# Six banks for the logits, one for the transpositions, key sums from SBUF, and another order within a step

## The chip, the cores and the metric

The kernel runs on one core of a Trainium2 chip. The time is the time on the device in microseconds, the median of several runs. Five engines work side by side, each through its own queue in order: TensorE (PE) multiplies matrices, VectorE (DVE), ScalarE (ACT) and GpSimd (POOL) work on rows of numbers, and SyncE (SP) starts DMAs. They wait for each other through semaphores. TensorE writes its results to PSUM, eight banks of 512 columns of 32 bits; everything else lies in SBUF.

## What is computed

A transformer layer with modulated layer norms. The part that matters here is its attention: 16 heads whose logits and probabilities are mixed with each other through small weights that depend on the token (`i` runs over two ranks).

```python
def _cross_head_proj(inputs, qw1, qw2, kw1, kw2, qdd, kdd):
    h_q = jnp.einsum('bnts,btin->btsi', inputs, qw1)
    out = inputs + jnp.einsum('btsi,btin->bnts', h_q, qw2)
    h_k = jnp.einsum('bnts,bsin->btsi', inputs, kw1)
    out = out + jnp.einsum('btsi,bsin->bnts', h_k, kw2)
    out = out + inputs * jnp.transpose(qdd, (0, 2, 1))[:, :, :, None]
    return out + inputs * jnp.transpose(kdd, (0, 2, 1))[:, :, None, :]
...
logits = jnp.einsum('bnth,bnsh->bnts', q, k)
logits = _cross_head_proj(logits, pre_qw1, pre_qw2, pre_kw1, pre_kw2, pre_qdd, pre_kdd)
logits = jnp.where(mask, logits, jnp.finfo(jnp.float32).min)
probs = jax.nn.softmax(logits, axis=-1)
probs = _cross_head_proj(probs, post_qw1, post_qw2, post_kw1, post_kw2, post_qdd, post_kdd)
o = jnp.einsum('bnts,bnsh->bnth', probs, v)
```

There are 2 batches of 512 tokens and 256 features. After the attention follows a mixture of 8 experts with a shared expert. All of it is in 32-bit floating point.

## The kernel before, in words

The attention runs once per batch `b`. The 512 tokens are four tiles of 128, the 16 heads four groups `g` of four heads `j`. A step `u` is one pair of a group and a tile `t` of queries (`t = u % 4`), so there are 16 steps (`STEPS`) and 64 heads to work off; `h` counts them. A query tile t sees 128 (t+1) keys, so a step's logits have 128 to 512 columns.

For each head of a step: ScalarE seeds a logits bank with a first term (`seed`, L633) and writes a second one to SBUF (`term`, into ZT, L639). TensorE adds the scores (`scores`, L1219) of all four heads, then head by head the terms of the keys (`key_terms`, L1232; their weights are diagonals DG that GpSimd makes, L466), and last a product with an identity that adds a large number above the diagonal, the causal mask (L1233). The sign of the logits is turned, so that the mask is a large positive number and the row's minimum is taken. VectorE adds bank and term and takes the minimum (`logits`, L888, into XH), ScalarE exponentiates (`exponential`, L648), VectorE inverts the row sums (L898), and GpSimd makes weights from the inverse (`sum_weights`: w1r, L475, and the diagonal matrices RD, L478). One step later VectorE adds the head to two sums over heads (`query_sums`, L908, into Hp). Four steps later (`T_LAG`) a tile of keys s is transposed: TensorE multiplies XH by RD (`transposes`, L1242) into bank 4 or 5, ScalarE copies it to PTS (`transposed`, L654), VectorE adds it from the bank to two more sums (`key_sums`, L919, into Hk). Five steps later (`V_LAG`) TensorE multiplies the copies with the values (`values`, L1254) into bank 6. When a group's last tile is through, ScalarE copies bank 6, TensorE transposes it (L1262) and VectorE reads it (`own_outputs`, L928).

The order on each engine is written by hand, in a loop over u and j that is the same on every engine. On TensorE a step starts with values and scores, then per head transposes and key terms; a transposition waits until the key sums two heads back have read its bank. The scores read QCg and KCg, copies of a group's rows that SyncE's DMAs make (L378), between which it also starts the loads of the first four experts' weights. Behind the loop GpSimd makes value factors (L486) and TensorE the products of the sums (L1290 and on).

## Time and profile before

| | before |
|---|---|
| time, median of 3 runs | 726.21 us (725.02 to 726.56) |
| the profiled execution | 725.29 us, span 723.6 us |
| busy: PE, VectorE, ScalarE, GpSimd | 571.2, 488.6, 341.9, 180.3 us |
| step loop of batch 0, of batch 1 | about 103 to 308 us, 374 to 577 us |
| TensorE's clock over the span | 0.931 of full speed |

The busy shares are means over stages with different limits: in a stretch in which two engines wait for each other in turn, neither is full. A row of the timeline gives start and duration in microseconds, and in square brackets how long the engine had been idle before it and what ended that. "x2" are two instructions in a row, and consecutive ones overlap a little, so that a pair's duration is less than twice one instruction's.

### The profile page before, as it was taken

To read this page: it belongs to the slowest core of one execution; us is meant where nothing else is said; L and a number is where in the kernel's file an instruction comes from. 1 tells how busy PE (TensorE), PEld (TensorE's weight loads), DVE (VectorE), ACT (ScalarE), POOL (GpSimd) and SP (SyncE) were. 2 spreads that over 40 slices of the span, in tenths; PEclk is the share of its full clock that TensorE was granted. 3 is DMA by queue.
4 is the path that set the end of the run, shared out by engine and by line. 5 is a ranking of instruction groups with operands and counts; after the bars stand their busy time and mean duration, and the time that the engine had idled before them with its cause. 6 is when DMAs were issued, how large, how long until landed. Compare 5 with 4: busy or idle time off the path is not lost.

```text
span 723.6 us, 11503 instructions
## 1 busy us (share of the span) xinstructions
PE 571.2 (79%) x3790; PEld 443.6 (61%) x3790; DVE 488.6 (68%) x1269; ACT 341.9 (47%) x879; POOL 180.3 (25%) x290
## 2 busy tenths in 40 slices
PE   3999987879688696687986888788696686879990
PEld 1787756758577574465855767567584474645650
DVE  4454854797978979654756788788979645753334
ACT  2455637776676663220638667486652311222330
POOL 1001423323233224000424332323224000351104
PEclk9899998999999997889899999899997899599996
DMA  8100000000000000000010202002000050021213
GB/s 302 50 2 0 18 13 1 29 2 30 1 1 30 0 3 0 1 1 0 30 44 2 73 1 75 0 1 74 1 1 1 22 196 1 0 87 47 85 52 123
DMA packets 20219, 25.45 MB, mean 35 GB/s; under 512 B 3041, under 2 KB 16097, under 8 KB 20161
## 3 DMA queue, kind: packets, MB, share of 16 engines
q1 hardware_dynamic: 18672, 20.66, 8.3%
q0 software_dynamic: 1488, 4.07, 1.8%
q8 instruction: 31, 0.51, 0.3%
q14 instruction: 28, 0.22, 0.1%
HBM read 14.49 MB, written 6.03 MB: 28 GB/s over the span
## 4 chain that ended last, share of the span: by engine, by line
issue 34%; PE 31%; POOL 16%; DVE 11%; ACT 4%; DMA 2%; SPq 1%; POOLq 0%; DVEq 0%; ACTq 0%
POOL DG L466 7%; PE bank L1391 4%; PE bank L1302 3%; PE bank L1307 3%; PE bank L1111 2%; POOL RD L478 2%; DVE late L919 2%; PE bank L1407 2%; PE bank L1168 2%; PE bank L1120 2%; PE bank L1242 2%; POOL w1r L475 2%; DVE early L908 1%; PE bank L1179 1%; PE bank L1190 1%
## 5 line engine op out<-in xcount | busy, mean ns | idle before, releaser
L919 DVE SCALAR_TENSOR_TENSOR late<-bank,W,late 128x512 f32<-128x512 f32 (+3 forms) x256 | 128.8, 544 | 14.4 <-ACT PT L654 8.7
L1232 PE MATMUL bank<-DG,HK 128*128 128x128 f32 x1024 | 136.1, 282 | 0.0
L1232 PEld LDWEIGHTS bank<-DG,HK 128*128 128x128 f32 x1024 | 127.2, 197 | 4.2 <-issue 3.6
L475 POOL TENSOR_TENSOR w1r<-W,rsum 128x4 f32<-128x4 f32 x64 | 13.0, 202 | 260.0 <-DVE rsum L898 260.0
L633 ACT ACTIVATE bank<-HQ,W 128x128 f32<-128x128 f32 (+3 forms) x128 | 65.0, 512 | 19.5 <-PE bank L1206 19.5
L908 DVE SCALAR_TENSOR_TENSOR early<-big,w1r,early 128x128 f32<-128x128 f32 (+3 forms) x128 | 65.5, 553 | 0.0
L466 POOL TENSOR_TENSOR DG<-ident,W 128x512 f32<-128x512 f32 x56 | 61.7, 1125 | 7.9 <-DVE big L832 7.9
L1254 PE MATMUL bank<-PT,VK 128*32 128x512 f32 (+3 forms) x128 | 26.0, 487 | 42.6 <-ACT big L654 23.1
L888 DVE CUSTOM_DVE_ANT_0 X<-bank,hT 128x128 f32<-128x128 f32 (+3 forms) x32 | 15.7, 491 | 59.5 <-PE bank L1233 51.0
L648 ACT ACTIVATE big<-big,rowmin 128x128 f32<-128x128 f32 (+3 forms) x64 | 35.8, 559 | 31.1 <-DVE rowmin L888 31.1
L654 ACT ACTIVATE PT<-bank 128x512 f32<-128x512 f32 (+3 forms) x64 | 27.3, 426 | 35.0 <-PE bank L1242 34.2
L648 ACT ACTIVATE X<-X,rowmin 128x128 f32<-128x128 f32 (+3 forms) x32 | 18.0, 562 | 46.8 <-DVE rowmin L888 46.7
L1219 PE MATMUL bank<-KCg,QCg 32*128 32x128 f32 (+3 forms) x256 | 27.5, 499 | 15.4 <-ACT bank L633 12.0
L908 DVE SCALAR_TENSOR_TENSOR early<-X,w1r,early 128x128 f32<-128x128 f32 (+3 forms) x64 | 39.5, 657 | 0.0
L1232 PE MATMUL bank<-big,HK 128*128 128x128 f32 x256 | 39.0, 275 | 0.0
L451 POOL COPY late<-big 128x256 f32<-128x256 f32 x8 | 5.0, 619 | 135.3 <-issue 64.7
L1242 PE MATMUL bank<-RD,big 128*128 128x128 f32 x96 | 19.3, 313 | 23.9 <-DVE late L919 23.9
L654 ACT ACTIVATE big<-bank 128x512 f32<-128x512 f32 (+3 forms) x64 | 26.9, 420 | 20.6 <-PE bank L1242 20.6
L1040 DVE SCALAR_TENSOR_TENSOR Y<-Y,bank 128x256 f32<-128x256 f32 x23 | 9.7, 420 | 39.1 <-ACT Y L711 39.1
L1254 PEld LDWEIGHTS bank<-PT,VK 128*32 128x32 f32 x128 | 4.8, 111 | 49.7 <-ACT big L654 26.9
L1232 PEld LDWEIGHTS bank<-big,HK 128*128 128x128 f32 x256 | 33.7, 192 | 0.0
L908 DVE SCALAR_TENSOR_TENSOR early<-late,w1r,early 128x128 f32<-128x128 f32 (+3 forms) x64 | 33.2, 559 | 0.0
(238 smaller groups left out, 1358.9 us busy)
## 6 DMA issues: line engine op xcount, KB each, us to landing
QCg<-QC SPq DMA_DIRECT2D x8, 256.0 KB, 2.2
KCg<-KC SPq DMA_DIRECT2D x8, 256.0 KB, 2.4
big<-in_gate_w SPq DMA_DIRECT2D x8, 256.0 KB, 2.8
big<-in_up_w SPq DMA_DIRECT2D x8, 256.0 KB, 3.0
big<-in_down_w SPq DMA_DIRECT2D x8, 256.0 KB, 3.9
slots_in<-late SPq DMA_DIRECT2D x1, 1920.0 KB, 11.7
DG<-slots_in POOLq DMA_DIRECT2D x15, 128.0 KB, 2.3
slots_out<-PT SPq DMA_DIRECT2D x15, 128.0 KB, 1.9
```

The costliest lines, as they stand in the source:

```text
L466: pool.tensor_tensor(DG[:, p, s, :, :, :] if s > 0 else DG0[g % 2][:, p, :, :, :], bc(bc(ident[:, :], 1, 2), 1, R), bc(w2, 3, P), ALU.mult ...
L475: pool.tensor_tensor(w1r[:, t, :, js], weights_of(b * TI + t)[:, 2, 0:2, heads], bc(rsum[:, t, js], 1, R), ALU.mult).then_inc(w1r_ready, 1)
L633: act.activation(logit_bank(4 * b * STEPS + h)[:, 0:P * (t + 1)], HQ[:, 0, TRI[t]:TRI[t + 1]], ACT.Copy, scale=weight(b * TI + t, 0, 2, 4 ...
L648: act.activation(x, x, ACT.Exp, bias=rowmin[:, t, j:j + 1], scale=-1.0, accum_out=rowsum[:, t, j:j + 1]).then_inc(exp_done, 1)
L654: act.activation(PTS[j][:, 0:P * (TI - s)], bank[4 + j % 2][:, 0:P * (TI - s)], ACT.Copy).then_inc(pt_ready, 1)
L908: ins = dve.scalar_tensor_tensor(hp, XH[j][:, TRI[t]:TRI[t + 1]], w1r[:, t, r, j:j + 1], hp, ALU.mult, ALU.add)
L919: ins = dve.scalar_tensor_tensor(hk, bank[4 + j % 2][:, 0:P * (TI - s)], weight(b * TI + s, 3, r, 4 * g + j), hk, ALU.mult, ALU.add)
L1219: pe.matmul(logit_bank(4 * U + j)[:, 0:P * (t + 1)], QCg[row:row + 32, P * t:P * (t + 1)], KCg[row:row + 32, 0:P * (t + 1)], start=False, ...
L1232: pe.matmul(bk[:, s * P:(s + 1) * P], HK[:, r, off:off + P], dg[:, r, :], start=False, stop=False, skip_group_check=True)
L1242: mm = pe.matmul(bank[4 + j % 2][:, (t - s) * P:(t - s + 1) * P], XH[j][:, TRI[t] + s * P:TRI[t] + (s + 1) * P], RD_T[t][j // 2][:, j % 2, ...
L1254: mm = pe.matmul(bank[6][32 * j:32 * j + 32, P * s:T], VK[:, s, 4 * g + j, :, :].rearrange("p u h -> p (u h)"), PTS[j][:, 0:P * (TI - s)], ...
L1391: mm = pe.matmul(bank[n % 2][:, :], src[:, c, :], w[:, c, :], start=(c == 0), stop=(c == KT - 1))
```

## The change

The logits get a sixth bank, bank 5, and the transpositions keep bank 4 alone. VectorE's key sums read ScalarE's copy in SBUF instead of the bank; there are six copies in turn. TensorE's transposition of a head waits for the copy of the head before. ScalarE copies a head's transposition one head earlier in its order, ahead of an exponential. TensorE multiplies the values after the second head of a step, and the scores of the next step at the end of a step. The mask's product on TensorE is gone; GpSimd puts the mask into the second term with an affine select of its 128 diagonal columns, and VectorE's logits wait for that. The scores read QC and KC directly, without the copies by DMA. VectorE reads a group's own outputs at the start of a step. The experts' early weights are loaded in one go, and the late ones also wait for the last sums.

```diff
@@ buffers, banks
-        QCg = sb("QCg", [P, T])
-        KCg = sb("KCg", [P, T])
...
-        PTS = [PT[:, 0, :], PT[:, 1, :], spare(T), spare(T)]
+        PTS = [PT[:, 0, :], PT[:, 1, :], spare(T), spare(T), spare(T), sb("PT5", [P, T])[:, :]]
...
-        LOGIT_BANKS = (0, 1, 2, 3, 7)
+        LOGIT_BANKS = (0, 1, 2, 3, 5, 7)
...
@@ SyncE
-            for b in range(B):
-                sp.wait_ge(stack_act, (b + 1) * 4 * TI)
-                for g in range(G):
-                    load_rows(b, g)
-                    if b == B - 1:
-                        sp.wait_ge(hk_mm, B * 8)
-                        sp.wait_ge(hk_copied, B * 8)
-                        sp.wait_ge(vk_ready, NT)
-                        load_expert(big[:, g * EW:(g + 1) * EW], gate_w[g], up_w[g], down_w[g], d_gu)
+            sp.wait_ge(hk_mm, B * 8)
+            sp.wait_ge(hk_copied, B * 8)
+            sp.wait_ge(vk_ready, NT)
+            for e in range(EARLY):
+                load_expert(big[:, e * EW:(e + 1) * EW], gate_w[e], up_w[e], down_w[e], d_gu)
 
             sp.wait_ge(own_mm, B * G)
+            sp.wait_ge(hp_added, 4 * B * STEPS)
+            sp.wait_ge(hk_added, 4 * B * STEPS)
@@ GpSimd
+                def masked_term(h):
+
+                    t, g = at(h // 4)
+                    pool.wait_ge(term_ready, 4 * b * STEPS + h + 1)
+                    z = ZT[h % 4][:, P * t:P * (t + 1)]
+                    pool.affine_select(out=z, in_=z, compare_op=ALU.is_ge, fill=MASKED, base=0, pattern=[[-1, P]], channel_multiplier=1).then_inc(masked_ready, 1)
...
+                for h in range(4):
+                    masked_term(h)
                 for u in range(STEPS + 1):
                     t, g = at(u)
                     if u >= 1:
                         sum_weights(u - 1, 1)
-                    if u < STEPS and (t < TI - 1 or g + 1 < G):
-                        for p in range(2):
-                            diagonals(*((g, p, t + 1) if t < TI - 1 else (g + 1, p, 0)))
-                    if u < STEPS:
-                        sum_weights(u, 0)
+                    for j in range(4):
+                        if j < 2 and u < STEPS and (t < TI - 1 or g + 1 < G):
+                            diagonals(*((g, j, t + 1) if t < TI - 1 else (g + 1, j, 0)))
+                        if j == 3 and u < STEPS:
+                            sum_weights(u, 0)
+                        if u + 1 < STEPS:
+                            masked_term(4 * u + 4 + j)
@@ ScalarE
+                def transposed(h):
+
+                    s = h // 4 % TI
+                    n = 4 * b * STEPS + h
+                    act.wait_ge(pt_mm, n + 1)
+                    after(act, hk_added, n - 5)
+                    after(act, pv_mm, (n - 6) // 4 + 1)
+                    act.activation(PTS[n % 6][:, 0:P * (TI - s)], bank[4][:, 0:P * (TI - s)], ACT.Copy).then_inc(pt_ready, 1)
...
-                        if 0 <= u - T_LAG < STEPS:
-                            transposed(u - T_LAG, j)
+                        h = 4 * u + j
+                        if 0 <= h + 1 - 4 * T_LAG < 4 * STEPS:
+                            transposed(h + 1 - 4 * T_LAG)
                         if u < STEPS:
                             exponential(u, j)
...
+                        if j == 1 and u >= V_LAG and (u - V_LAG) % TI == TI - 1:
+                            own_copied((u - V_LAG) // TI)
@@ VectorE
-                    dve.wait_ge(term_ready, h + 1)
+                    dve.wait_ge(masked_ready, h + 1)
...
-                        ins = dve.scalar_tensor_tensor(hk, bank[4 + j % 2][:, 0:P * (TI - s)], weight(b * TI + s, 3, r, 4 * g + j), hk, ALU.mult, ALU.add)
+                        ins = dve.scalar_tensor_tensor(hk, PTS[h % 6][:, 0:P * (TI - s)], weight(b * TI + s, 3, r, 4 * g + j), hk, ALU.mult, ALU.add)
...
-                for u in range(STEPS + V_LAG):
+                for u in range(STEPS + V_LAG + 1):
+                    if u > V_LAG and (u - V_LAG) % TI == 0:
+                        own_outputs((u - V_LAG) // TI - 1)
@@ TensorE
-                    if t == 0:
-                        pe.wait_ge(d_rows, 32 * (b * G + g + 1))
...
-                    pe.matmul(bk[:, t * P:(t + 1) * P], ident_b[:, :], mask_b[:, :], start=False, stop=True, skip_group_check=True).then_inc(logit_mm, 1)
+                    mm.then_inc(logit_mm, 1)
...
-                    after(pe, hk_added, h - 1)
+                    after(pe, pt_ready, h)
...
+                scores(0)
                 for u in range(STEPS + V_LAG):
-                    if u >= V_LAG:
-                        values(u - V_LAG)
-                    if u < STEPS:
-                        scores(u)
                     for j in range(4):
                         if 0 <= u - T_LAG < STEPS:
                             transposes(u - T_LAG, j)
                         if u < STEPS:
                             key_terms(u, j)
-                        if j == 1 and u >= V_LAG and (u - V_LAG) % TI == TI - 1:
-                            own_transposes((u - V_LAG) // TI)
+                        if j == 1 and u >= V_LAG:
+                            values(u - V_LAG)
+                    if u >= V_LAG and (u - V_LAG) % TI == TI - 1:
+                        own_transposes((u - V_LAG) // TI)
+                    if u + 1 < STEPS:
+                        scores(u + 1)
```

On TensorE, the rows around the first step with t = 3 that also has transpositions. In the kernel before, the last head with 384 columns, then values, scores and the next step's first head:

```order
L1242 MATMUL bank5<-Y,big 128x128
L1242 MATMUL bank5<-qkw_s,big 128x128
L1232 MATMUL bank2<-big,HK 128x128 x2
L1232 MATMUL bank2<-DG,HK 128x128 x4
L1233 MATMUL bank2<-mask_b,ident_b 128x128
L1254 MATMUL bank6<-PT,VK 32x256 x2
L1254 MATMUL bank6<-big,VK 32x256 x2
L1219 MATMUL bank3<-KCg,QCg 128x512
L1219 MATMUL bank7<-KCg,QCg 128x512
L1219 MATMUL bank0<-KCg,QCg 128x512
L1219 MATMUL bank1<-KCg,QCg 128x512
L1242 MATMUL bank4<-late4,X 128x128
```

In the changed kernel, from the same place:

```order
L1243 MATMUL bank4<-Y,big 128x128
L1243 MATMUL bank4<-qkw_s,big 128x128
L1233 MATMUL bank1<-big,HK 128x128 x2
L1233 MATMUL bank1<-DG,HK 128x128 x4
L1220 MATMUL bank2<-KC,QC 128x512
L1220 MATMUL bank3<-KC,QC 128x512
L1220 MATMUL bank5<-KC,QC 128x512
L1220 MATMUL bank7<-KC,QC 128x512
L1243 MATMUL bank4<-late4,X 128x128
L1233 MATMUL bank2<-big,HK 128x128 x2
L1233 MATMUL bank2<-DG,HK 128x128 x6
L1243 MATMUL bank4<-late4 128x128
```

The values no longer stand between two steps; they follow the second head of the step.

On GpSimd, one step of the kernel before, with the second half of the weights of the step before it (DG are the diagonals of the next step, RD and w1r the weights made from the inverse sums):

```order
L475 TENSOR_TENSOR w1r<-W,rsum 128x2x2
L478 TENSOR_TENSOR RD<-ident,rsum 128x256
L466 TENSOR_TENSOR DG<-ident,W 128x512 x2
L475 TENSOR_TENSOR w1r<-W,rsum 128x2x2
L478 TENSOR_TENSOR RD<-ident,rsum 128x256
```

The same step of the changed kernel:

```order
L464 TENSOR_TENSOR w1r<-W,rsum 128x2x2
L467 TENSOR_TENSOR RD<-ident,rsum 128x256
L455 TENSOR_TENSOR DG<-ident,W 128x512
L474 AFFINE_SELECT hT<-hT 128x128
L455 TENSOR_TENSOR DG<-ident,W 128x512
L474 AFFINE_SELECT Y<-Y 128x128
L474 AFFINE_SELECT X<-X 128x128
L464 TENSOR_TENSOR w1r<-W,rsum 128x2x2
L467 TENSOR_TENSOR RD<-ident,rsum 128x256
L474 AFFINE_SELECT big<-big 128x128
```

Four selects on the second terms (hT, Y, X and big hold the four ZT) have come between the diagonals and the weights.

On ScalarE, at the boundary to the first step with transpositions. Before, from the last exponential of the step with t = 3 on (L648 exponential, L633 seed, L639 term, L654 copy of a transposition):

```order
L648 ACTIVATE big,rowsum<-big,rowmin 128x512
L633 ACTIVATE bank0<-HQ,W 128x256
L639 ACTIVATE big<-HQ,W 128x128
L654 ACTIVATE PT<-bank4 128x512
L648 ACTIVATE X,rowsum<-X,rowmin 128x128
```

In the changed kernel:

```order
L657 ACTIVATE PT<-bank4 128x512
L648 ACTIVATE big,rowsum<-big,rowmin 128x512
L633 ACTIVATE bank3<-HQ,W 128x256
L639 ACTIVATE big<-HQ,W 128x128
L657 ACTIVATE PT<-bank4 128x512
L648 ACTIVATE X,rowsum<-X,rowmin 128x128
```

The first copy of a step's transpositions now stands ahead of the last exponential of the step before.

## Rows read from the trace of the kernel before

**Rows 1.** Stretch, busy us of PE, PEld, DVE, ACT, POOL; the two step loops
```profile
103.00:308.00 205.00, 157.83 (x1301) 130.30 (x1301) 159.02 (x424) 125.08 (x325) 58.98 (x100) 0.94 0.02 9
...
374.00:577.00 203.00, 156.08 (x1301) 127.95 (x1301) 159.19 (x424) 123.79 (x324) 59.10 (x100) 0.95 0.07 25
```

**Rows 2.** The same view, the four steps of batch 0's third group
```profile
185.00:198.00 13.00, 7.86 (x63) 5.86 (x63) 12.64 (x27) 7.31 (x21) 3.29 (x5) 0.95 0.01 2
...
198.00:209.00 11.00, 9.48 (x75) 7.67 (x74) 8.27 (x28) 8.09 (x20) 3.53 (x6) 0.90 0.00 1
...
209.00:221.00 12.00, 10.28 (x94) 8.65 (x91) 8.69 (x27) 8.62 (x21) 4.07 (x8) 1.00 0.01 1
...
221.00:232.00 11.00, 10.36 (x103) 9.71 (x101) 8.97 (x26) 6.52 (x21) 3.09 (x6) 1.00 0.13 50
```

**Rows 3.** Chain that ended last: start, us, what; step 4 of each batch
```profile
140.83 2.00 POOL DG L466 x2
...
409.20 2.00 POOL DG L466 x2
```

**Rows 4.** Timeline at the start of a t=3 step: start, us, engine, line
```profile
218.66 0.41 PE L1254 MATMUL bank<-PT,VK 128*32 128x256 f32 x2 [1.39 <-ACT big L654]
...
219.23 1.14 PE L1219 MATMUL bank<-KCg,QCg 32*128 32x512 f32 x8
...
222.41 0.22 PE L1233 MATMUL bank<-mask_b,ident_b 128*128 128x128 bf16 x1
...
222.74 1.95 PE L1232 MATMUL bank<-DG,HK 128*128 128x128 f32 x16
...
222.85 0.69 DVE L888 CUSTOM_DVE_ANT_0 X<-bank,hT 128x512 f32<-128x512 f32 x1 [2.47 <-PE bank L1233]
```

**Rows 5.** Groups by line and shape, 140 to 267 us: count, busy, mean ns
```profile
L919 DVE SCALAR_TENSOR_TENSOR late<-bank,W,late 128x512 f32<-128x512 f32 x24 | 16.8, 741 | 0.2
...
L908 DVE SCALAR_TENSOR_TENSOR early<-big,w1r,early 128x512 f32<-128x512 f32 x12 | 8.4, 742 | 0.0
```

**Rows 6.** Timeline where VectorE and GpSimd overlap; last, durations of one line
```profile
153.54 2.09 POOL L466 TENSOR_TENSOR DG<-ident,W 128x512 f32<-128x512 f32 x2
...
154.16 1.62 DVE L908 SCALAR_TENSOR_TENSOR early<-X,w1r,early 128x128 f32<-128x128 f32 x2
...
157.10 0.60 DVE L908 SCALAR_TENSOR_TENSOR early<-late,w1r,early 128x128 f32<-128x128 f32 x2
...
279.33 1.78 DVE L908 SCALAR_TENSOR_TENSOR early<-X,w1r,early 128x512 f32<-128x512 f32 x2
...
285.56 1.40 DVE L908 SCALAR_TENSOR_TENSOR early<-big,w1r,early 128x512 f32<-128x512 f32 x2
...
L486 POOL TENSOR_TENSOR DG<-VK,W x16: 613/842/1068, 278.3 to 553.3; 128x256 f32<-128x256 f32 x16
```

**Rows 7.** Groups by line and shape: GpSimd and a ScalarE copy
```profile
L466 POOL TENSOR_TENSOR DG<-ident,W 128x512 f32<-128x512 f32 x20 | 20.5, 1045 | 0.0
...
L478 POOL TENSOR_TENSOR RD<-ident,rsum 128x256 f32<-128x256 f32 x12 | 7.4, 613 | 0.0
...
L413 POOL TENSOR_SCALAR_AFFINE_SELECT ident<-ident 128x128 f32<-128x128 f32 x1 | 0.3, 287 | 0.2 <-POOL ident_b L410 0.2
...
L654 ACT ACTIVATE PT<-bank 128x512 f32<-128x512 f32 x6 | 3.5, 576 | 0.0
```

**Rows 8.** Timeline at the end of each step loop, batch 1's last sums in the second row
```profile
277.37 0.16 DVE L898 RECIPROCAL rsum<-rowsum 128x2 f32<-128x2 f32 x1
...
546.97 0.16 DVE L898 RECIPROCAL rsum<-rowsum 128x2 f32<-128x2 f32 x1
...
308.16 1.08 PE L1290 MATMUL bank<-ident,early 128*128 128x128 f32 x4 [1.07 <-DVE O L929]
```

**Rows 9.** Timeline at the start of batch 0's first group
```profile
107.21 0.29 DVE L888 CUSTOM_DVE_ANT_0 X<-bank,hT 128x128 f32<-128x128 f32 x1 [4.21 <-ACT X L639]
...
111.96 1.24 PE L1219 MATMUL bank<-KCg,QCg 32*128 32x256 f32 x8 [3.31 <-ACT bank L633]
```

24 lines of the change are left out of this document (5 added, 19 removed).

## The prediction

> **What bounds the kernel now.** I read first the busy times of the two step loops, then those of single steps, then the timeline around the starts of steps, and last the places where VectorE and GpSimd work together. The profiled execution took 725.3 us, 1.7 more than its span of 723.6, and 0.9 less than the median of the runs, 726.2. The change touches the two step loops, some 205 and 203 us [rows 1]. In each of them VectorE is busy 159 us, PE 157, ScalarE 125, GpSimd 59 [rows 1]: nothing is full, so the loop is bound by waits between engines, and VectorE could save 44 us a loop at most.
>
> Four steps (t = 0 to 3) make a group, and there are four groups in a batch. The windows of one group sum to 47 us with 38.6 of VectorE [rows 2]: the t=0 step is nearly full (12.6 of 13), the other three leave it 2.7, 3.3 and 2.0 us idle. The timeline shows why. At the start of a t=3 step PE waits 1.39 us for ScalarE's last copy before the values, then scores for 1.14, and VectorE gets its first logits after an idle 2.47 us [rows 4]. So PE's values and scores stand in the way of the first logits, and that is what the new order removes.
>
> The second thing to see is what VectorE does while GpSimd works. A pair of query sums of 128 columns takes 0.60 us alone, and 1.62 when two diagonals of GpSimd run beside it [rows 6]. The first diagonal had about 0.40 us left and the second had all of its 1.04. A pair of 512 columns takes 1.40 alone, and 1.78 while GpSimd makes value factors [rows 6]; those last 613 ns at the least and 842 in the median [rows 6], so GpSimd is held up too. The two take turns, one instruction each. Both operands of the query sums (L908) lie in SBUF. The key sums (L919) read one from PSUM: 24 of them at 512 columns average 741 ns, the same as undisturbed query sums [rows 5], although the diagonals of each step start beside them. PSUM is what shields the key sums now.
>
> A rule of the Trainium skill stands behind this reading (SBUF — State Buffer, section Who interferes with whom): a VectorE instruction with two SBUF inputs contends with a GpSimd instruction that reads SBUF, and the loser blocks for the whole instruction. The trace agrees on who contends, but the charge is less than the whole instruction: 0.38 us of 0.61 [rows 6]. What the full charge would make is worked out as a rival below.
>
> **The change part by part.**
>
> *Mask matmuls, row copies.* PE loses 128 mask matmuls; between the mask at 222.41 and the next key terms at 222.74 only some 0.06 us is the mask's own [rows 4], 1 us a group, on an engine with room. The DMAs of QCg and KCg go; no wait for them shows at the step starts. Both 0, since VectorE hides them. The late expert loads wait for the last sums as well, which end with the loop as the old signal does, and what they load is wanted only behind the products and the routing that follow the loop: 0, or a few us if those loads are short of time.
>
> *Scores at the step's end, values in its middle, six banks.* These remove VectorE's waits at the starts of steps. With them gone VectorE is the bound: PE's t=3 head is 1.95 us of key terms and some 0.2 of transposition (four heads and 1.1 of scores make 9.7, less the overlap that the modelled ends contain), VectorE's own t=3 step is 9.0 [rows 2, 4], and with what follows here it is longer. A group then costs VectorE's own work: 38.57 less the 0.4 us in which it stood behind GpSimd, 38.2 [rows 2]. Saved on the third group: 8.8 of 47.
>
> *Key sums from SBUF.* The instructions are no faster, 741 against 742 ns [rows 5]. But now four fifths of VectorE's time has two SBUF operands, and GpSimd's work, which hid in the idle time and behind the key sums, is charged to it. Price of one GpSimd instruction: 0.61 us cost 0.38, so 0.23 is free; a diagonal of 1.04 [rows 7] costs 0.81. The other sample gives the same: 1.02 of delay is 0.22 for the remainder and 0.80 for the second diagonal [rows 6]. Per step: two diagonals, 1.62; two RD products (0.61 [rows 7]), 0.38 each, of which a third hides behind the logits, 0.5; the four masks: the nearest rows are the affine select of 0.287 [rows 7] less the free 0.23, 0.06, and the whole 0.287; nothing at all if VectorE idles. I take 0.1 for three of four, nearer to the first since the 0.23 was measured on this engine, 0.3. Sum 2.4 per step, 9.7 per group.
>
> *The mask as a wait.* Logits h+4 now wait for GpSimd, queued behind a diagonal. VectorE needs 9 us for four heads and GpSimd 4.9 for its ten instructions of a step, so there are some 4 us to spare. What is queued behind a select is the next diagonal, which PE wants a step later: 0.
>
> *Transpositions in one bank, copied a head earlier.* In ScalarE's queue the last exponential of a step now stands behind the first copy of the next. At a group's boundary that copy needs four transposed blocks (0.9 us at the 0.11 of rows 4), which need an RD product, 0.61, plus the copy, 0.58 [rows 7]; then the exponential, about 0.7, before VectorE can invert the sums. From the first inversion of the old step to the second: 0.4 + 0.61 + 0.9 + 0.58 + 0.7 and hand-overs of 0.1 to 0.3, 3.7 us, against 2.7 of VectorE's work in between. One new wait of 1.0 us a group; it could be 0 or 3.
>
> Groups two to four of batch 0 ran from 140.83 to 277.37, 136.5 us, and of batch 1 from 409.20 to 546.97, 137.8 [rows 3, 8]. After: 38.2 + 9.7 + 1.0 = 48.9 us each; 0.9 less in the first, which has no own outputs, and 1.6 less in the last, which makes fewer diagonals. Together 144.2: 7.7 and 6.4 more.
>
> *First group.* 107.21 to 140.83 is 33.6 us [rows 3, 9]. PE waits 3.31 us for ScalarE's seeds at its second step [rows 9], and with six banks that seed is issued a head earlier. After: one extra seed and the first masks at the start, 6.9 us for step 0; then 6.4 (ScalarE), 7.5, and 9.2 (VectorE with GpSimd): 30.0. 3.6 saved.
>
> *End of the loop.* 277.37 to 308.16 is 30.8 us [rows 8]. PE's transpositions no longer wait for key sums, so VectorE runs through: 0.1, eight undisturbed pairs of 512 columns at 1.32 to the next (1.40 each, overlapping [rows 6]), 10.6; eight value factors and an RD product at 0.38, 3.4; key sums of 384, 256 and 128 columns, 9.5 as an estimate between 1.40 and 0.60 a pair; own outputs twice, 1.7. Sum 25.3: 5.5 saved.
>
> Sum: 2 x (-3.6 - 5.5) + 7.7 + 6.4 = -4.1 us. The profiled execution becomes 721.2, and with the median's 0.9 us more, about 722.
>
> **The rivals.**
>
> *A, the forecast.* The waits go and GpSimd's work takes their place: 722, between 712 and 734 as the price of a step moves by a few tenths (0.3 us a step is 7 us in 24 steps). 0.47.
>
> *B, the charge is smaller.* GpSimd finds VectorE's logits and waits more often, or the key sums hold it off. With half the price, 4.9 us less in each of six groups, 29: 693. 0.17. With none, 9.7 x 6 less the 3 for diagonals never made, and 7 at the ends: 660. Against it speaks the 1.62 pair; for it only that this is one sample of its kind. 0.06.
>
> *C, slower: the charge is the whole instruction.* In the middle of every step, on VectorE's sums. Two diagonals 2.08, two RD products 1.22 less 0.6 behind logits, three selects 0.86: 3.5 a step, 14.2 a group, 4.5 more in six groups and 2 at each end: 31 more, 753. It decides early: the forecast has 4.1 us to lose, so from 10.4 us a group instead of 9.7 the change is slower. By the skill's rule, whose loser blocks for the whole instruction, this is the result; the trace's 0.38 for 0.61 speaks against it, its single samples for keeping it. 0.18.
>
> *D, the copy ahead of the exponential costs 3 us, not 1,* at eight boundaries: 16 more, 738. For it: RD products are now themselves behind a select and taking turns with VectorE. 0.12.
>
> **How the numbers follow.** What a measurement of this kernel can tell is about 0.2%, 1.5 us. A's chance splits into 0.27 faster, 0.11 within, 0.09 slower. With B all faster and C and D slower: 0.50, 0.11, 0.39. Outside the range should be 2 in 10: it leaves out the far B and part of the near one, and the upper part of C: 690 to 745. The likeliest case's own range is 712 to 734.
>
> **What would show it.** VectorE's busy time in a loop should rise from 159 to about 190 us, and its idle time fall from 44 to 15 at most: key sums of 512 columns averaging 0.9 us or more instead of 741 ns, and query sums too. Diagonals should last longer than 1.04 in many places. The 2.47 us wait at t=3 should be gone, and a wait of 1 us for ScalarE's exponential stand before the inversion at t=0. If the key sums stay at 741, B is right; if their mean passes 1.1, C. If PE's wait on ScalarE's copies or VectorE's on the masks is long, a step I put at 0 failed.

## The result, and the profile after

The change makes the kernel slower: 739.33 us median (734.91 to 741.09, 4 runs), against 725.62 (724.01 to 726.56, 4 runs) of the kernel before on the same chip, a ratio of 1.0182 with a 95% interval of [1.0129, 1.0235]. I had forecast 722. The page of the profile after: span, busy times, and two of the rows in 40 slices (VectorE's busy tenths, and TensorE's granted clock in tenths).

```profile
span 739.0 us, 11611 instructions
...
PE 585.1 (79%) x3664; PEld 453.1 (61%) x3664; DVE 536.3 (73%) x1269; ACT 341.1 (46%) x879; POOL 260.7 (35%) x418
...
DVE  4354847799999998453857799898999653763334
...
PEclk8899999999899996589899899999997789599996
```

VectorE now runs at 7 to 9 tenths through most of both loops, then drops, and where it drops the clock does too (5 in slice 17). The windows of the two loops, of the third group (it answers to the sum of [rows 2]), of the two ends, and of the last part of the first end, all of the kernel after (columns as in [rows 1]):

```profile
103.00:317.70 214.70, 166.35 (x1240) 136.13 (x1239) 183.22 (x426) 124.77 (x325) 103.58 (x166) 0.87 0.00 1
383.00:594.30 211.30, 161.62 (x1238) 132.06 (x1237) 184.01 (x424) 123.26 (x324) 103.66 (x166) 0.91 0.05 16
...
186.20:233.30 47.10, 38.60 (x313) 32.39 (x313) 45.87 (x106) 30.64 (x82) 25.05 (x40) 0.95 0.00 1
...
279.60:317.70 38.10, 24.46 (x119) 15.92 (x119) 26.13 (x45) 7.49 (x17) 9.93 (x10) 0.59 0.00 1
558.70:594.20 35.50, 23.38 (x119) 15.27 (x118) 26.10 (x45) 7.49 (x17) 9.93 (x10) 0.69 0.00 1
...
294.50:317.70 23.20, 17.12 (x72) 9.96 (x73) 11.28 (x26) 4.22 (x11) 0.00 (x0) 0.50 0.00 1
```

VectorE's busy time rose by 24 and 25 us a loop over [rows 1]. Its idle time went from 46 and 44 us to 31 and 27. Of what is left, 12 and 9 us lie at the ends, and most of the rest in the first groups; the third group has 1.2 us of idle time in 47.1. That group had also taken 47 us before, with 38.6 of VectorE [rows 2]: the waits went, and work at a higher price filled their place. The ends are another thing: 30.8 and 30.6 us had become 38.1 and 35.5.

The span grew by 15.4 us. The stages of a batch begin with the first logits of step 0, the first logits of step 4 and the last inversion of row sums, and the end of the loop lasts to the first transposition of the sums:

| stage | forecast, batches 0 and 1 | measured |
|---|---|---|
| first group | -3.6, -3.6 | -1.8, -0.7 |
| groups two to four | +7.7, +6.4 | +3.2, +3.3 |
| end of the loop | -5.5, -5.5 | **+7.3, +5.0** |
| sum | -4.1 | +16.3 |

The rest of the span gives 0.9 us back. The misses are +4.7, -7.6 and +23.3 us. The end of the loop alone turns the sign. Here it is, in the timeline of the kernel after, which the last row leaves for what follows (it answers to the last of [rows 8]):

```profile
286.44 0.46 PE L1243 MATMUL bank<-RD,X 128*128 128x128 f32 x2 [0.34 <-ACT big L657]
...
292.25 1.40 DVE L911 SCALAR_TENSOR_TENSOR early<-big,w1r,early 128x512 f32<-128x512 f32 x2
293.57 0.41 DVE L931 TENSOR_TENSOR O<-bank,DD 128x256 f32<-128x256 f32 x1
294.02 0.42 DVE L932 TENSOR_TENSOR O<-bank,O 128x256 f32<-128x256 f32 x1
...
294.50 1.07 PE L1255 MATMUL bank<-PT,VK 128*32 128x512 f32 x2 [5.58 <-DVE O L932]
...
306.98 0.88 DVE L922 SCALAR_TENSOR_TENSOR late<-big,W,late 128x256 f32<-128x256 f32 x2 [1.71 <-ACT big L657]
307.09 0.77 PE L1243 MATMUL bank<-Y,big 128*128 128x128 f32 x2 [0.56 <-ACT big L657]
307.65 0.63 PE L1243 MATMUL bank<-qkw_s,big 128*128 128x128 f32 x2
308.32 0.38 ACT L657 ACTIVATE PT<-bank 128x256 f32<-128x256 f32 x1 [1.38 <-PE bank L1243]
...
317.73 1.51 PE L1292 MATMUL bank<-ident,early 128*128 128x128 f32 x6 [1.07 <-DVE O L932]
```

The last group's values (L1255) write bank 6, which the third group's own outputs (L931, L932) read. These own outputs now stand at the start of step 17, behind all that VectorE does in step 16. PE reaches the values early, waits 5.58 us, and the remaining transpositions wait behind them in its queue. Then the single bank sets the pace: PE transposes 1.2 us, ScalarE copies 0.38, PE waits 0.56 in all, and VectorE, whose pair takes 0.88, is idle 1.71 us in the row shown and 0.88 before the next pair. And PE does it at a granted clock of 0.50, its lower level of 1.2 GHz, for all 23 us after the wait: a pair that took 0.46 us before it takes 0.77 after.

The end of batch 1 shows the same turns with the clock back in part. From its own outputs on it takes 20.6 us at a granted clock of 0.67, and the heads shown are transposed at full speed. The last two rows are from batch 0, for heads of the same width:

```profile
573.57:594.20 20.63, 14.56 (x72) 8.02 (x72) 11.26 (x26) 4.23 (x11) 0.00 (x0) 0.67 0.00 1
...
577.75 0.46 PE L1243 MATMUL bank<-RD,big 128*128 128x128 f32 x2 [0.67 <-ACT big L657]
...
579.33 0.46 PE L1243 MATMUL bank<-Y,X 128*128 128x128 f32 x2 [0.67 <-ACT PT L657]
...
298.68 0.77 PE L1243 MATMUL bank<-RD,big 128*128 128x128 f32 x2 [0.67 <-ACT PT L657]
...
300.98 0.77 PE L1243 MATMUL bank<-Y,X 128*128 128x128 f32 x2 [0.67 <-ACT PT L657]
```

The turn of a head of 384 columns, from its first transposition to that of the next head, takes 1.58 us at full speed (577.75 to 579.33) and 2.30 us at the lower clock (298.68 to 300.98). VectorE's pair for it takes 1.15. So the turns over one bank hold VectorE up at either clock, and the lower clock makes them longer.

### The profile page after: what moved, and what is told of

The parts are those of the page before. It is cut to its first block, busy times and chain, and to the rows that moved or that the text cites. A ratio compares the mean times of both kernels' runs of the same rounds, so it can differ in the third digit from the quotient of the medians.

```text
span 739.0 us, 11611 instructions
## 1 busy us (share of the span) xinstructions
PE 585.1 (79%) x3664; PEld 453.1 (61%) x3664; DVE 536.3 (73%) x1269; ACT 341.1 (46%) x879; POOL 260.7 (35%) x418
## 4 chain that ended last, share of the span: by engine, by line
PE 43%; DVE 24%; issue 14%; ACT 9%; POOL 6%; DMA 2%; SPq 1%; DVEq 1%; POOLq 0%; ACTq 0%
DVE late L922 9%; DVE early L911 7%; PE bank L1243 7%; PE bank L1233 5%; PE bank L1393 4%; PE bank L1304 3%; ACT bank L633 3%; PE bank L1309 2%; PE bank L1193 2%; PE bank L1114 2%; PE bank L1182 2%; PE bank L1409 2%; PE bank L1123 2%; PE bank L1171 2%; ACT big L648 2%
## 5 line engine op out<-in xcount | busy, mean ns | idle before, releaser
L922 DVE SCALAR_TENSOR_TENSOR late<-PT,W,late 128x512 f32<-128x512 f32 (+3 forms) x130 | 81.6, 667 | 8.3 <-ACT PT L657 8.1
L922 DVE SCALAR_TENSOR_TENSOR late<-big,W,late 128x256 f32<-128x256 f32 (+3 forms) x126 | 80.2, 676 | 8.9 <-ACT big L657 8.6
L633 ACT ACTIVATE bank<-HQ,W 128x128 f32<-128x128 f32 (+3 forms) x128 | 65.0, 513 | 20.0 <-PE bank L1209 20.0
L911 DVE SCALAR_TENSOR_TENSOR early<-big,w1r,early 128x128 f32<-128x128 f32 (+3 forms) x128 | 72.3, 604 | 0.0
L455 POOL TENSOR_TENSOR DG<-ident,W 128x512 f32<-128x512 f32 x56 | 68.7, 1228 | 8.1 <-DVE big L835 8.1
L657 ACT ACTIVATE big<-bank 128x256 f32<-128x256 f32 (+3 forms) x63 | 26.8, 425 | 48.8 <-PE bank L1243 48.5
L648 ACT ACTIVATE big<-big,rowmin 128x128 f32<-128x128 f32 (+3 forms) x64 | 35.7, 558 | 26.9 <-DVE rowmin L891 26.1
L657 ACT ACTIVATE PT<-bank 128x512 f32<-128x512 f32 (+3 forms) x65 | 27.6, 425 | 43.2 <-PE bank L1243 43.1
L911 DVE SCALAR_TENSOR_TENSOR early<-late,w1r,early 128x128 f32<-128x128 f32 (+3 forms) x64 | 43.4, 717 | 0.0
L1233 PE MATMUL bank<-big,HK 128*128 128x128 f32 x256 | 41.8, 289 | 0.0
L1255 PE MATMUL bank<-big,VK 128*32 128x256 f32 (+3 forms) x126 | 28.7, 528 | 14.2 <-DVE O L932 13.8
L1220 PE MATMUL bank<-KC,QC 32*128 32x128 f32 (+3 forms) x256 | 26.8, 487 | 14.8 <-ACT bank L633 14.8
L1255 PE MATMUL bank<-PT,VK 128*32 128x512 f32 (+3 forms) x130 | 28.7, 540 | 9.1 <-DVE O L932 8.7
L1243 PEld LDWEIGHTS bank<-RD,big 128*128 128x128 f32 x96 | 15.4, 220 | 31.0 <-issue 14.4
L464 POOL TENSOR_TENSOR w1r<-W,rsum 128x4 f32<-128x4 f32 x64 | 21.0, 328 | 34.3 <-DVE rsum L901 34.2
```

The costliest lines, as they stand in the source:

```text
L455: pool.tensor_tensor(DG[:, p, s, :, :, :] if s > 0 else DG0[g % 2][:, p, :, :, :], bc(bc(ident[:, :], 1, 2), 1, R), bc(w2, 3, P), ALU.mult ...
L633: act.activation(logit_bank(4 * b * STEPS + h)[:, 0:P * (t + 1)], HQ[:, 0, TRI[t]:TRI[t + 1]], ACT.Copy, scale=weight(b * TI + t, 0, 2, 4 ...
L648: act.activation(x, x, ACT.Exp, bias=rowmin[:, t, j:j + 1], scale=-1.0, accum_out=rowsum[:, t, j:j + 1]).then_inc(exp_done, 1)
L657: act.activation(PTS[n % 6][:, 0:P * (TI - s)], bank[4][:, 0:P * (TI - s)], ACT.Copy).then_inc(pt_ready, 1)
L911: ins = dve.scalar_tensor_tensor(hp, XH[j][:, TRI[t]:TRI[t + 1]], w1r[:, t, r, j:j + 1], hp, ALU.mult, ALU.add)
L922: ins = dve.scalar_tensor_tensor(hk, PTS[h % 6][:, 0:P * (TI - s)], weight(b * TI + s, 3, r, 4 * g + j), hk, ALU.mult, ALU.add)
```

## The experiments

Each run is compared with runs of the kernel before on its own chip (medians 725.1 to 725.6). "Last stretch" is from the first logits of the last step to the first transposition of the sums, in the two batches; "groups" are the first three of batch 0 in the profiled execution.

| kernel | time, us | ratio to before, 95% | groups | last stretch |
|---|---|---|---|---|
| before | 725.3 | 1 | 33.7, 44.3, 47.1 | 39.6, 39.4 |
| after | 739.3 | 1.0182 [1.0129, 1.0235] | 31.8, 46.3, 47.1 | 49.1, 46.2 |
| k_sbuf_alone | 744.7 | 1.0263 [1.0224, 1.0303] | 32.9, 46.8, 49.8 | 42.6, 41.8 |
| order_alone | **707.0** | 0.9727 [0.9683, 0.9771] | 33.7, 42.4, 43.5 | 41.5, 40.8 |
| after_end_both | 722.0 | 0.9957 [0.9939, 0.9975] | 31.9, 47.2, 48.0 | 38.1, 37.7 |
| after_pe_mask | 736.4 | 1.0156 [1.0118, 1.0195] | 31.4, 47.3, 48.6 | 42.6, 47.1 |
| order_own_early | 707.9 | 0.9752 [0.9726, 0.9779] | 33.6, 42.4, 43.5 | 38.5, 41.7 |
| order_key_sums_sbuf | 725.6 | 1.0008 [0.9991, 1.0025] | 33.2, 46.0, 47.1 | 39.2, 39.0 |
| after_own_early | 736.4 | 1.0137 [1.0108, 1.0166] | 32.1, 47.2, 48.0 | 45.4, 44.5 |
| after_double_diag | 777.9 | 1.0701 [1.0666, 1.0736] | 34.6, 53.0, 53.7 | 47.9, 47.8 |
| after_two_banks_end | 726.3 | 0.9998 [0.9973, 1.0022] | 31.5, 47.2, 47.1 | 40.5, 40.3 |
| before_double_diag | 750.7 | 1.0318 [1.0263, 1.0373] | 35.2, 48.6, 48.8 | 39.6, 39.1 |
| after_copy_behind | 742.7 | 1.0228 [1.0187, 1.0269] | 31.3, 46.1, 47.9 | 46.6, 41.9 |
| order_copy_ahead | 719.0 | 0.9904 [0.9863, 0.9945] | 34.5, 45.1, 45.2 | 38.2, 41.1 |

### The change in two halves

**k_sbuf_alone** is the kernel before with this edit (and the late loads waiting for the key sums, as in the changed kernel):

```diff
-    ins = dve.scalar_tensor_tensor(hk, bank[4 + j % 2][...], weight(...), hk, ALU.mult, ALU.add)
+    ins = dve.scalar_tensor_tensor(hk, PTS[j][...], weight(...), hk, ALU.mult, ALU.add)
```

> The kernel before with one edit: the key sums read ScalarE's copy in SBUF instead of the bank (the late expert loads then also wait for the last key sums). If it is the turn-taking of VectorE and GpSimd that costs, the key sums stay at about 741 ns where GpSimd rests and grow where the diagonals run beside them; VectorE's busy time per loop rises from 159 us by 8 to 20, and the kernel is 8 to 25 us slower than 726. The rival, that the key sums' operand does not matter and the loss lies in the order alone, expects 0 within 2 us.

**order_alone** is the changed kernel with these parts put back:

```diff
-        LOGIT_BANKS = (0, 1, 2, 3, 5, 7)
+        LOGIT_BANKS = (0, 1, 2, 3, 7)         # transpositions on bank[4 + j % 2]
...
-    ... PTS[h % 6] ...                         # key sums, L922
+    ... bank[4 + j % 2] ...
...
-                    after(pe, pt_ready, h)     # TensorE's wait before a transposition
+                    after(pe, hk_added, h - 1)
...
-    transposed(h + 1 - 4 * T_LAG)              # ScalarE, ahead of the exponential
+    transposed(h - 4 * T_LAG)                  # behind it
...
-    masked_term(...)                           # GpSimd; VectorE waits for the term alone
+    pe.matmul(bk[:, t * P:(t + 1) * P], ident_b[:, :], mask_b[:, :], ...)
```

> The changed kernel with the new order kept (scores at the step's end, values in its middle, scores from QC and KC, own outputs at the start of a step) and the rest undone: five logits banks, transpositions in banks 4 and 5, key sums from the bank, copy behind the exponential, mask on TensorE. If turn-taking ate the gain of the order, VectorE's busy time per loop falls back to about 160 us and the three middle groups take 41 to 43 us each instead of 45 to 47: 690 to 705 us in all, less if the end of the loop stays as long as in the changed kernel. The rival, that the order itself is worth nothing because VectorE and TensorE wait for each other in turn anyway, expects 720 to 730.

Measured: +19 us for the one, with VectorE's busy time at 170 and 173 us a loop, and -18 for the other. The 707.0 of order_alone is 2 us above the range I expected; its middle groups, 42.4 and 43.5 us in the table, lie about the upper edge of what I expected. What is called the order here holds everything of the change that is not undone above: scores and values at their new places, scores without the copies by DMA, own outputs at the start of a step, six copies in turn, the expert loads. These were not told apart. **order_key_sums_sbuf** adds the read from SBUF to order_alone, and with it TensorE's transposition waits for the copy two heads back:

> This kernel is order_alone with one more edit: the key sums read the SBUF copy of the transposed head and not the bank, and so the transposition two heads later waits for the copy and not for the key sums. It is the reading from SBUF in the new order, without the sixth logits bank, without the single transposition bank and without the mask on GpSimd. In the old order the same edit cost 19 us (744.7 against 725.6). Theory 1 (turn-taking at the SBUF port, whatever the order): the key sums' mean of the 512-wide form rises from 739 ns to over 830 ns, and the kernel costs 10 to 20 us over order_alone: 717 to 727. Theory 2 (the bank's earlier release pays for the port, since the transpositions run ahead): 700 to 710. Theory 3 (what cost time was the wait for the copy ahead of the first head, which this order has too): the means stay and the time is still 715 or more.

It costs 18.5 us there, as much as in the old order, and lands on the time of the kernel before (Theory 1). Loops of order_alone, then the 512-column forms of the key sums (L918) and query sums (L907) in its whole span:

```profile
103.00:301.50 198.50, 161.25 (x1302) 131.74 (x1299) 163.84 (x424) 124.32 (x325) 59.08 (x100) 0.92 0.00 1
...
182.90:226.50 43.60, 36.97 (x327) 30.78 (x326) 40.88 (x107) 30.39 (x81) 14.24 (x25) 1.00 0.01 2
...
L918 DVE SCALAR_TENSOR_TENSOR late<-bank,W,late 128x512 f32<-128x512 f32 x64 | 44.8, 739 | 1.0 <-ACT big L653 0.5 <-ACT PT L653 0.5
...
L907 DVE SCALAR_TENSOR_TENSOR early<-X,w1r,early 128x512 f32<-128x512 f32 x16 | 14.8, 961 | 0.0
```

And the same of order_key_sums_sbuf:

```profile
103.00:309.00 206.00, 158.50 (x1301) 132.69 (x1300) 179.09 (x424) 124.07 (x325) 67.56 (x100) 0.93 0.00 1
...
186.60:233.30 46.70, 38.54 (x323) 32.52 (x322) 44.92 (x104) 30.40 (x81) 16.17 (x25) 0.93 0.01 2
...
L918 DVE SCALAR_TENSOR_TENSOR late<-PT,W,late 128x512 f32<-128x512 f32 x34 | 30.0, 920 | 0.3 <-ACT PT L653 0.3
...
L918 DVE SCALAR_TENSOR_TENSOR late<-big,W,late 128x512 f32<-128x512 f32 x30 | 26.6, 926 | 0.3 <-ACT big L653 0.3
```

The instructions are the same but for the operand. From the bank they take 739 ns, as undisturbed [rows 5]; from SBUF 920. Over all widths the key sums are busy 128.5 us in order_alone and 161.6 in this kernel; GpSimd's busy time rises as well, 59.1 to 67.6 a loop.

### What a diagonal costs

Both kernels with each diagonal made twice:

```diff
     pool.tensor_tensor(DG, ident, weights, ALU.mult).then_inc(pair_ready, 1)   # shortened
+    after(pool, ex_done, 2 * TI * (b * G + g) + 2 * s + p)
+    pool.tensor_tensor(EX, ident, weights, ALU.mult).then_inc(ex_done, 1)   # same shape, scratch tile
```

> The changed kernel with every diagonal multiplication of GpSimd done a second time into a scratch tile, 64 more instructions of some 1.1 to 1.2 us, 32 in each batch's four groups. It prices GpSimd's work beside VectorE's in this kernel. Theory 1 (turn-taking, each instruction of GpSimd adds some 0.8 us to VectorE while VectorE bounds the loop): 48 of the 64 stand in stretches where VectorE has no idle time, +25 to +40 us, 765 to 780. Theory 2 (VectorE's charge hides in waits for TensorE and ScalarE): +0 to +10 us, 739 to 750. Theory 3 (the diagonals are needed by TensorE's next products, and lateness of GpSimd itself adds to the charge): over +60 us.

> The kernel before with every diagonal multiplication of GpSimd done a second time into a scratch tile, 64 more instructions. In the changed kernel the same edit cost 38 us (777.9 against 739.3), 0.6 us for each and 0.84 us in a middle group. Theory 1 (the cost is the SBUF port, and the key sums that read a PSUM bank don't meet GpSimd there): only those that fall on query sums and on key sums' weights are charged, some 0.2 us each or less: +3 to +15 us, the key sums' means (741, 611, 479, 345 ns) unchanged. Theory 2 (the cost is GpSimd's own lateness: TensorE gets its diagonals later): the same in both kernels, +30 us or more. Theory 3 (GpSimd is idle enough): within 3 us.

On the changed kernel it cost 38.5 us for 64 diagonals, Theory 1. A middle group with eight more of them is 5.7 to 6.7 us longer, 0.72 to 0.83 each, where my prediction charged 0.81. VectorE's own busy time in groups two and three of batch 0 rose by 5.7 and 5.6 us, some 0.7 a diagonal, so most of the cost stands in VectorE's own instructions. On the kernel before it cost 25.3 us, more than Theory 1 allowed (15) and less than Theory 2 (30). The forms of before_double_diag say which mechanism it is:

```profile
L923 DVE SCALAR_TENSOR_TENSOR late<-bank,W,late 128x512 f32<-128x512 f32 x64 | 44.8, 740 | 1.4 <-ACT PT L658 1.0
...
L912 DVE SCALAR_TENSOR_TENSOR early<-X,w1r,early 128x512 f32<-128x512 f32 x16 | 18.6, 1201 | 0.0
```

The key sums stay at 740 ns beside twice the diagonals; the query sums behind the first head, with both operands in SBUF, last 1201. All query sums together rise from 138.2 to 160.5 us, VectorE in all from 488.6 to 516.0, 27 us, about the 25 of the time. The mechanism is that of Theory 1: VectorE and GpSimd take turns where VectorE's operands both lie in SBUF. Only my bound was too low, as the second diagonals land on query sums here.

### The end of the loop

**after_end_both** is the changed kernel with two edits, **after_own_early** has the first alone, **after_two_banks_end** the second:

```diff
@@ VectorE: the third group's own outputs inside step 16, not at the start of step 17
-                    if u > V_LAG and (u - V_LAG) % TI == 0:
+                    if u > V_LAG and (u - V_LAG) % TI == 0 and u != STEPS + 1:
                         own_outputs((u - V_LAG) // TI - 1)
...
+                        if u == STEPS and j == 2:
+                            own_outputs(G - 2)
@@ TensorE, ScalarE: from head 48 of a batch, two transposition banks in turn
+        def turned_bank(h):
+            return bank[5 if h >= 4 * (STEPS - TI) and h % 2 == 1 else 4]
...
-                    after(pe, pt_ready, h)
+                    drain = 4 * u >= 4 * (STEPS - TI)
+                    if drain and j % 2 == 1:
+                        pe.wait_ge(logit_read, 4 * (b + 1) * STEPS)
+                    after(pe, pt_ready, h - 1 if 4 * u + j > 4 * (STEPS - TI) else h)
```

> The changed kernel with two edits at the end of each loop: VectorE reads the third group's own outputs after the third head of step 16 instead of at the start of step 17, and from head 48 on the transpositions use banks 4 and 5 in turn. If the end is long because TensorE waits for the own outputs and then shares one bank with ScalarE's copies, the end of a loop falls from 38 and 35.5 us to 25 to 29, and the kernel from 739 to 717 to 724. The rival, that the end is long because TensorE runs at its lower clock whatever it waits for, expects at most 5 us.

> The changed kernel with only the own outputs of the third group moved from the start of step 17 into step 16, behind its third head. With this and the alternating transposition bank at the end together the time was 722.0 instead of 739.3, and the last stretch (start of step 15 to the first transposition of the batch's end) 38 us instead of 49 and 46. Theory 1 (the own outputs standing behind all of VectorE's work of step 16 hold the values product, and so TensorE): nearly all of the gain, 722 to 728. Theory 2 (the single bank shared by turns between TensorE and ScalarE, at the lower granted clock, is the price): a third or less, 733 to 737.

> The changed kernel with only the alternation of two transposition banks (4 and 5) from head 48 of each batch on; the own outputs stay at the start of step 17. The own outputs alone gave 736.4, both edits together 722.0, the changed kernel 739.3. Theory 1 (the two costs add: the wait of the last values products for the own outputs, some 5 us where it shows, and the turns of TensorE and ScalarE over one bank): 725 to 730, the last stretch 41 to 44 us. Theory 2 (the single bank is nearly all of it, and with two banks the own outputs are hidden): 721 to 725, the last stretch 38 to 39 us. Theory 3 (either edit alone gives little, since the other wait takes its place): 734 to 738.

Both edits give back 17.3 us and bring the last stretch below that of the kernel before. The rival of after_end_both, that the lower clock is the cause whatever PE waits for, had at most 5 us and falls. Alone, the second gives 13.1 and the first 3.0: nearly additive, though the 3.0 by itself lies within the two intervals. Theory 1 of after_own_early falls, its Theory 2 holds. The time of after_two_banks_end is that of its Theory 1, its last stretch, 40.5 and 40.3 us, a little below. So the single bank is the greater part: with a second one the 13.1 us come back although the wait for the own outputs is still in the profile. Rows of after_two_banks_end, a window of its end and its timeline:

```profile
271.00:309.40 38.40, 22.42 (x157) 17.42 (x156) 33.27 (x65) 10.42 (x25) 10.70 (x12) 0.82 0.00 1
...
295.07 1.07 PE L1262 MATMUL bank<-PT,VK 128*32 128x512 f32 x2 [8.54 <-DVE O L936]
...
297.95 0.63 PE L1250 MATMUL bank<-qkw_s,big 128*128 128x128 f32 x2
...
300.54 0.46 PE L1250 MATMUL bank<-Y,late 128*128 128x128 f32 x2
300.69 0.38 ACT L661 ACTIVATE big<-bank 128x256 f32<-128x256 f32 x1 [0.30 <-PE bank L1250]
...
301.68 2.85 DVE L926 SCALAR_TENSOR_TENSOR late<-big,W,late 128x256 f32<-128x256 f32 x6
```

Here too PE waits (8.54 us) and starts at the lower level, a pair at 0.63. But with a second bank it then runs without a gap from 295.07 on, at 300.54 a pair takes 0.46 again, and VectorE gets six key sums in a row. In batch 0 of the kernel after, with a gap of 0.46 to 0.67 us before most heads, the clock stayed at 0.50 to the end. Over the window shown the granted clock is 0.82 here.

**order_own_early** moves the own outputs in order_alone in the same way:

> This kernel is order_alone (the new order of the steps, five logits banks, transpositions on banks 4 and 5, key sums from the bank, copy behind the exponential, mask as a matrix product) with one more edit: the own outputs of the third group are computed inside step 16, behind its third head, instead of at the start of step 17. In order_alone the stretch from the start of step 15 to the first transposition of the batch's end takes 41.5 and 40.8 us, where the kernel before takes 39.6 and 39.4. If the own outputs at the start of step 17 hold up the last values products, as they did in the changed kernel (49.1 and 46.2 us, and 38.1 and 37.7 with the end mended), this kernel gives back 2 to 4 us per batch: about 700 to 703 us. Rival: with two transposition banks the own outputs wait behind other work anyway, and it stays at 706 to 708.

No gain in the time, 707.9 against 707.0, as the rival had it. The last stretch is 3.0 us shorter in batch 0 and 0.9 longer in batch 1, and the four runs of order_alone spread from 703.3 to 712.5, so a gain of a few us can't be excluded. The 700 to 703 of the expectation isn't reached.

### The mask on GpSimd

**after_pe_mask** has no selects and the mask's product on PE; VectorE's logits wait for the second term alone.

> The changed kernel with the mask back on TensorE and GpSimd's 128 selects gone; VectorE waits for the second term alone. If each select on two-operand sums costs VectorE a tenth of a microsecond as forecast, 5 to 13 us less than 739; if it costs the whole 0.29, 25 to 35 less. If the selects only hid in waits, 0, or 2 more for TensorE's mask products.

It is 3.0 us faster with 128 selects fewer, 0.02 each, a difference within the intervals. GpSimd's busy time falls from 103.6 to 69.5 us in the first loop, VectorE's is 183.2 with the selects and 183.9 without. Selects cost VectorE nothing that shows.

### The copy's place

**after_copy_behind** puts `transposed(h - 4 * T_LAG)` back behind the exponential in the changed kernel, **order_copy_ahead** puts it ahead in order_alone.

> The changed kernel with ScalarE's copy of the transposed head put back behind the exponential, seed and copy-ahead order undone and nothing else. My prediction's last rival charged the copy ahead of the exponential 3 us at each of the group boundaries, where VectorE's reciprocals wait 1.1 to 4.0 us for the exponential (22.1 us over 12). Theory 1 (that wait is the copy's place): the boundary waits shrink to under 1 us each, 722 to 733. Theory 2 (the waits at the boundaries come from TensorE's late logits, and with the copy behind, the single transposition bank comes free later): 739 to 760, slower than the changed kernel.

> order_alone (707.0) with the copy of the transposed head ahead of the exponential, as in the changed kernel; two transposition banks, key sums from the bank. Theory 1 (with two banks the copy ahead only delays the exponential by its 0.5 us or so where ScalarE is late): 707 to 711. Theory 2 (it costs at the group boundaries, 2 to 4 us each at six of them): 718 to 730. Theory 3 (an earlier copy frees values products, a gain): 702 to 706.

In the changed kernel the copy ahead is no loss (742.7 with the copy behind, against 739.3, a difference within the intervals), with two banks it is a loss of 12 us. Both times are those of Theory 2; the reasons hold only in part. The waits (us in total, times, longest), of after first, then of after_copy_behind:

```profile
DVE rsum L901 <- ACT big L648: 22.1, 12, 4.0
PE bank L1243 <- ACT big L657: 13.9, 23, 2.0
PE bank L1243 <- ACT PT L657: 9.7, 17, 2.0
```

```profile
PE bank L1243 <- ACT big L657: 39.8, 38, 3.5
PE bank L1243 <- ACT PT L657: 29.7, 35, 3.5
...
DVE rsum L901 <- ACT big L648: 4.8, 4, 2.0
```

VectorE's wait falls from 22.1 to 4.8 us, so it does come from the copy's place, as Theory 1 had it; and PE's waits for the one bank rise from 23.6 to 69.5, as Theory 2 had it. From its first logits to the first transposition of the sums a batch takes 209.3 and 204.3 us here, against 209.6 and 207.1 in the kernel after: what the wait gives back inside the loops is 3 us at most, and the time as a whole isn't shorter. The same wait in order_copy_ahead, and in order_alone:

```profile
DVE rsum L897 <- ACT big L644: 24.5, 26, 1.9
```

```profile
DVE rsum L897 <- ACT big L644: 6.7, 6, 1.9
```

It grew by 17.8 us, next to 12 us of time, and it stands at 26 places, not at the group boundaries alone, where Theory 2 had put it.

## Why the prediction was wrong

**What failed: the end of the loop.** I wrote "PE's transpositions no longer wait for key sums, so VectorE runs through" and "5.5 saved". VectorE doesn't run through. I had given no price to the values' wait for the own outputs, though the change moves these behind all of step 16, and I had priced the single bank only where it meets an exponential, at a group's boundary. At the end little other work lies between two transpositions, so PE and ScalarE take turns over it, PE at half its clock for all of it in batch 0 and for much of it in batch 1. Up to the first own outputs the end ran as forecast: 15.0 us in my sum, 14.9 in both batches. What lies behind them took 23.2 and 20.6 us for some 10.3. The result is +7.3 and +5.0 for -5.5 each, 23 us; after_end_both takes 17.3 away with two edits there and leaves 722.0, its ends at 27.5 and 27.4 us against the 25.3 of the forecast, and the loop's other stages within 1.4 us of those of the kernel after. That this is the number I had forecast is an accident: the other terms miss by +4.7 and -7.6.

**First group, mis-sized.** 31.8 and 30.5 us for the 30.0 and 27.6 of the forecast. Its last wait is one that I had put in the middle groups, at 1.0 us. Timeline of the kernel after, from GpSimd's product to the first logits of step 4:

```profile
135.38 0.98 POOL L467 TENSOR_TENSOR late<-ident,rsum 128x256 f32<-128x256 f32 x1
136.42 0.72 PEld L1243 LDWEIGHTS bank<-RD,X 128*128 128x128 f32 x4 [2.98 <-POOL late L467]
136.42 1.01 PE L1243 MATMUL bank<-RD,X 128*128 128x128 f32 x4 [2.79 <-POOL late L467]
...
138.33 0.60 ACT L657 ACTIVATE PT<-bank 128x512 f32<-128x512 f32 x1 [3.89 <-PE bank L1243]
138.82 0.71 ACT L648 ACTIVATE big<-big,rowmin 128x512 f32<-128x512 f32 x1
...
139.66 0.17 DVE L901 RECIPROCAL rsum<-rowsum 128x2 f32<-128x2 f32 x1 [3.76 <-ACT big L648]
```

The chain is the one of the prediction: product, transposition, copy, exponential, inversion. Its product took 0.98 us, not 0.61, and at this first boundary VectorE has no key sums yet with which to cover the chain: 3.76 us here, and 1.12, 1.11 and 1.83 at the later boundaries of batch 0. Of rival D that is the mechanism, at one boundary of four in a batch. Its edit undone gives nothing back in the time and 3 us at most in the loops (after_copy_behind), so D as a cause of the result falls; that its 738 lies next to the 739.3 measured is luck.

**Middle groups, direction right, size too large.** VectorE's busy time in groups two to four of batch 0, by windows of these stretches, rose from 115.8 to 135.4 us, 6.5 a group for my 9.7; a group became 1.1 us longer, not 2.1 to 2.6. The diagonal was priced about right, 0.81 against the 0.72 to 0.83 by which one more lengthens a group. The selects were not: 1.2 us a group for none. The rest of the gap isn't told apart by a run; products and diagonals that fall on logits could make it. The whole charge of rival C doesn't show: by it the key sums' mean had to pass 1.1 us, and it is 0.92 and 0.84 at 512 columns (0.741 before [rows 5]):

```profile
L922 DVE SCALAR_TENSOR_TENSOR late<-PT,W,late 128x512 f32<-128x512 f32 x34 | 30.0, 921 | 0.0
...
L922 DVE SCALAR_TENSOR_TENSOR late<-big,W,late 128x512 f32<-128x512 f32 x30 | 23.9, 836 | 0.0
...
L911 DVE SCALAR_TENSOR_TENSOR early<-late,w1r,early 128x512 f32<-128x512 f32 x16 | 17.6, 1137 | 0.0
```

The rule cited there (Trainium skill, SBUF — State Buffer, Who interferes with whom) holds here on who meets whom for diagonals and sums, shown by order_key_sums_sbuf and before_double_diag. The charge of a whole instruction, which rival C drew from it, is more than a diagonal cost: 0.83 us at most for one that alone takes 1.04 [rows 7]. And the selects, which read SBUF too, cost nothing that can be seen.

**What held.** The 2.47 us wait before the logits at t = 3 is gone; the order alone is worth 18 us (725.3 to 707.0). Of the 8.8 us that the prediction saved on the third group before any charge, order_alone shows 3.6 (43.5 for 47.1): VectorE is busy 40.9 us there, not 38.2, and still idle for 2.7. The key sums' read from SBUF spends the same 18.5. Taking the mask from PE to GpSimd shows no gain. From the sums of batch 1 to the end of the span the kernel after is 1.3 us shorter, so the later loads cost nothing that shows. VectorE's busy time in a loop is 183 and 184 us for "about 190", its idle time 31 and 27 for "15 at most"; 12 and 9 us of it lie at the end, where I had none.

**The ledger**, in medians (those of the kernel before agree within 0.6 us on all chips): 725.3 before; the new order with two transposition banks, 707.0; with the key sums from SBUF 725.6; with one bank, six logits banks and the copy ahead, 736.4; with the mask on GpSimd 739.3. The third step, 10.8 us, is one edit of three parts; after_two_banks_end finds 13.1 at the end of the loops, so in the rest these parts give some 2 us back. What the sixth bank alone is worth wasn't tried; first groups with it are 0.7 to 2.3 us shorter than those of order_key_sums_sbuf.

order_alone is the fastest kernel measured, 2.7% below the kernel before.

## What to carry to other kernels

Price a change of buffers in the tail of a pipeline apart from its steady state: a bank that two engines share can cost little while other work lies between, and sets the pace once there is none. Here after_pe_mask, with one bank (and the sixth logits bank and the copy ahead), spends 2.3 and 0.5 us more than order_key_sums_sbuf in groups two to four of its batches, and 2.7 and 7.4 us more at the ends. An operand in PSUM can be worth more than the bank that it blocks, if GpSimd works in SBUF beside it; ask which instructions it shields before freeing it. And where an edit bundles a reordering with a new source for an operand, measure them apart: here one was worth -18 us and the other +18.5.

## What the runs showed of the hardware

One more diagonal of GpSimd beside VectorE instructions with both operands in SBUF added some 0.7 us to VectorE's busy time and 0.72 to 0.83 to the group, where it takes 1.04 alone; key sums from PSUM kept their mean of 740 ns even with twice the diagonals. An affine select of 128 columns, 0.35 to 0.49 us in the mean, cost it nothing that can be seen.

After PE had stood for 5.58 us, its granted clock was 0.50 for the next 23 us, in which it was busy 17.1 us with a gap before most heads; after 8.54 us and then work without a gap the row at 300.54 is back at full speed, 2.4 GHz. Such gaps stood beside the higher level too: in batch 1 the rows at 577.75 and 579.33 run at full speed with a gap of 0.67 us before each, and the window from 573.57 on has 0.67 in the mean. One turn over the bank, for a head of 384 columns, took 2.30 us at the lower level and 1.58 at the higher. What the clock cost the kernel as a whole was not measured apart.
